# One-core graph convolution with layer norm: aggregation matmuls spread between the tiles of the next fetch on TensorE

## The diff under test

TensorE now works in slots, one for each group: the 13 tiles of the aggregate are cut into runs of 4, 3, 3 and 3, and behind each run stands one own tile of the group of the next turn. `relate` and `turn_rel` go into the slot of `u` = 0. The gathers of a group are counted by three semaphores of three each. GpSimd's `keep_pace` waits are gone; only the wait at the head of a fetch stays. ScalarE and VectorE run the same operations in another order.

```diff
-            def keep_pace(i, u, k):
-                if k in (0, 2, 4):
-                    pool.wait_ge(own_done[u], own_turns(i, u) * OWN[u] + (2 + k // 2))
...
             def fetch(i, u, odd):
                 if not is_first(i):
                     pool.wait_ge(agg_ready[u], i)
...
                 for j in range(OWN[u], GT):
-                    keep_pace(i, u, j - OWN[u])
                     pool.indirect_dma_start(
                         rows[:, u, j, :], None, x_parts,
-                        ...).then_inc(rows_in[u] if j < LATE else late_in[u], 16)
+                        ...).then_inc((rows_in[u], mid_in[u], late_in[u])[(j - OWN[u]) // 3], 16)
```

ScalarE's turn:

```diff
+                if not is_first(i):
+                    if more:
+                        narrow_sources(i + 1, 0, not odd)
+                    take_pair(i, 0, 1, odd)
+                    take_agg(i - 1, 0)
+                    if more:
+                        act_picks(i + 1, 0, 0, not odd)
+                        act_picks(i + 1, 0, 1, not odd)
                     take_pair(i, 1, 0, odd)
                 if more:
                     act_picks(i + 1, 0, 2, not odd)
+                    act_picks(i + 1, 0, 3, not odd)
+                if not is_first(i):
+                    group_indices(i, 1)
+                if more:
+                    narrow_sources(i + 1, 1, not odd)
+                if not is_first(i):
+                    take_pair(i, 1, 1, odd)
+                    take_agg(i - 1, 1)
+                if more:
+                    act_picks(i + 1, 1, 0, not odd)
+                    act_picks(i + 1, 1, 1, not odd)
+                    take_pair(i + 1, 0, 0, not odd)
+                    act_picks(i + 1, 1, 2, not odd)
+                    act_picks(i + 1, 1, 3, not odd)
                 if not is_first(i):
                     take_rel(i - 1)
                 if more:
                     group_indices(i + 1, 0)
```

VectorE's turn and TensorE's:

```diff
-                if not is_first(i):
-                    add_rel(i - 1)
+                if not isinstance(i, int) or i > 1:
+                    add_rel(i - 2)
...
+            def may_fetch(i, u):
                 if not is_first(i):
                     pe.wait_ge(pick_ready[u], (own_turns(i, u) + 1) * VPICK)
                     pe.wait_ge(act_pick_ready[u], own_turns(i, u) + 1)
                 if not isinstance(i, int) or i > 1:
                     pe.wait_ge(own_rows[1], own_turns(i, 1) * 4)
...
+            def slot(i, u, more):
+                at = window_starts(i, u)
+                may_aggregate(i, u)
+                aggregate(i, u, at, 0, OWN[u])
+                if more:
+                    may_fetch(i + 1, u)
+                    own_tile(i + 1, u, 0)
+                aggregate(i, u, at, OWN[u], MIDDLE)
+                if more:
+                    own_tile(i + 1, u, 1)
+                if u == 0 and not is_first(i):
+                    relate(i - 1)
+                aggregate(i, u, at, MIDDLE, LATE)
+                if more:
+                    own_tile(i + 1, u, 2)
+                aggregate(i, u, at, LATE, GT)
+                if more:
+                    own_tile(i + 1, u, 3)
+                if u == 0 and not is_first(i):
+                    turn_rel(i - 1)
```

More of the change, by code:

```diff
@@ L28, in gnn_resnorm @@
     OWN = (4, 4)
-    LATE = GT - 3
+    MIDDLE, LATE = GT - 6, GT - 3
+    assert MIDDLE - OWN[0] == LATE - MIDDLE == GT - LATE == 3
     assert OWN == (4, 4)
@@ L176, in gnn_resnorm @@
         xT_done, xT_taken = sem("xT_done"), sem("xT_taken")
-        gidx_ready, rows_in, late_in = sem2("gidx_ready"), sem2("rows_in"), sem2("late_in")
+        gidx_ready, rows_in, mid_in, late_in = sem2("gidx_ready"), sem2("rows_in"), sem2("mid_in"), sem2("late_in")
         first_in = sem("first_in")
@@ L245, in is_first @@
             return isinstance(i, int) and i == 0
-        def is_last(i):
-            return isinstance(i, int) and i == LAST
         def go_general(eng):
@@ L336, in _ @@
             pool.wait_ge(parts_out, 64)
-            def keep_pace(i, u, k):
-                if is_first(i):
-                    return
-                if k in (0, 2, 4):
-                    pool.wait_ge(own_done[u], own_turns(i, u) * OWN[u] + (2 + k // 2))
[L344 to L354, removed]
             def fetch(i, u, odd):
@@ L366, in fetch @@
                 for j in range(OWN[u], GT):
-                    keep_pace(i, u, j - OWN[u])
                     pool.indirect_dma_start(
                         rows[:, u, j, :], None, x_parts,
-                        bass.IndirectOffsetOnAxis(ap=gidx[:, u, j:j + 1], axis=0)).then_inc(rows_in[u] if j < LATE else late_in[u], 16)
+                        bass.IndirectOffsetOnAxis(ap=gidx[:, u, j:j + 1], axis=0)).then_inc((rows_in[u], mid_in[u], late_in[u])[(j - OWN[u]) // 3], 16)
             def turn(i, odd):
@@ L486, in turn @@
             def turn(i, odd, more=True):
-                if more and not is_first(i):
-                    narrow_sources(i + 1, 0, not odd)
                 if not is_first(i):
[L490 to L493, removed]
+                    if more:
[5 more added lines that the diff above has]
+                        act_picks(i + 1, 0, 1, not odd)
                     take_pair(i, 1, 0, odd)
[L495 to L498, removed]
                 if more:
                     act_picks(i + 1, 0, 2, not odd)
+                    act_picks(i + 1, 0, 3, not odd)
[12 more added lines that the diff above has]
+                    act_picks(i + 1, 1, 3, not odd)
                 if not is_first(i):
@@ L503, in turn @@
                 if more:
-                    act_picks(i + 1, 0, 3, not odd)
                     group_indices(i + 1, 0)
[L506 to L516, removed]
             group_loop(act, turn, last=LAST)
             turn(LAST, False, more=False)
+            take_agg(LAST, 0)
             take_agg(LAST, 1)
@@ L680, in turn @@
                 else:
+                    add_rel(i - 1)
                     add_x()
@@ L766, in _ @@
             edge_transposes(src_f, own[0:2], srcT_done)
-            def fetch_own(i, u, odd):
+            def may_fetch(i, u):
                 if not is_first(i):
@@ L777, in fetch_own, with own_tile @@
                     pe.wait_ge(own_rows[0], i * 4)
-                def product(h, b):
+            def own_tile(i, u, h):
+                if u == 1 and h == 2:
+                    pe.wait_ge(own_rows[0], (i + 1) * 4)
+                for b in range(NB):
+                    if is_first(i) and h == 0 and b < VPICK:
+                        pe.wait_ge(pick_ready[u], b + 1)
+                    elif is_first(i) and h == 0 and b == VPICK:
+                        pe.wait_ge(act_pick_ready[u], 1)
                     hot = pick[u][:, b, h * P:(h + 1) * P] if b < VPICK else code[u][:, b - VPICK, h * P:(h + 1) * P].bitcast(f8)
-                    return nc.tensor.matmul(own_slot(u, h), hot,
+                    last = nc.tensor.matmul(own_slot(u, h), hot,
                                             xp[:, b, 0:SPLIT, :].rearrange("p s d -> p (s d)"), start=(b == 0), stop=(b == NB - 1))
[L782 to L791, removed]
+                last.then_inc(own_done[u], 1)
             def window_starts(i, u):
@@ L796, in window_starts, with may_aggregate @@
                     skip_runtime_bounds_check_because="clamped when it was worked out")[1]
-            def aggregate(i, u, odd, at):
+            def may_aggregate(i, u):
                 pe.wait_ge(agg_copied[u], i * 3 + 1)
@@ L808, in aggregate @@
                     pe.wait_ge(first_in, 16 * OWN[u])
[L809 to L813, removed]
+            def aggregate(i, u, at, first, last):
+                landed = {OWN[u]: rows_in[u], MIDDLE: mid_in[u], LATE: late_in[u]}
+                for j in range(first, last):
+                    if j in landed:
+                        pe.wait_ge(landed[j], (i + 1) * 48)
                     for s in range(SPLIT):
-                        last = nc.tensor.matmul(
+                        ins = nc.tensor.matmul(
                             agg[u][:, int(j >= HALF[1]), bass.ds(at[j], KEYS)],
@@ L818, in aggregate @@
                             start=(j in HALF and s == 0), stop=(j + 1 in HALF and s == SPLIT - 1), skip_group_check=True)
-                last.then_inc(agg_ready[u], 1)
+                if last == GT:
+                    ins.then_inc(agg_ready[u], 1)
+            def slot(i, u, more):
[18 more added lines that the diff above has]
+                    turn_rel(i - 1)
             def relate(i):
@@ L837, in _ @@
             pe.wait_ge(idx_done, 2)
-            fetch_own(0, 0, False)
+            may_fetch(0, 0)
+            for h in range(OWN[0]):
+                own_tile(0, 0, h)
             pe.wait_ge(krel_cast, 1)
@@ L856, in turn @@
             def turn(i, odd, more=True):
-                if has_own(i, 1):
-                    fetch_own(i, 1, odd)
                 if is_first(i):
```

(10 more changed lines are left out.)

## The computation

```python
h = feat[src]
def step(m, rw):
    r, w_r = rw
    mask = jnp.where(etypes == r, 1.0, 0.0)
    return m + mask[:, None] * (h @ w_r), None
m, _ = jax.lax.scan(step, zeros, (jnp.arange(16), weight))
out = jax.ops.segment_sum(m, dst, num_segments=3125)
x = layernorm(x + out)
```

## Baseline

| what | value |
|---|---|
| time before, median of 3 runs | 749.97 us (749.84 to 750.89) |
| the profiled execution: its own time, its span | 749.81 us, 747.6 us |
| TensorE (PE) matmul, busy | 705.4 us, 94% |
| VectorE (DVE) busy | 605.0 us, 81% |
| ScalarE (ACT) busy | 574.3 us, 77% |
| GpSimd (POOL) busy | 540.1 us, 72% |
| chain of waits that ended last | PE 91%, of it own L780 67%, agg L815 16%, rel L828 7% |
| TensorE busy between 200 and 650 us | 446.95 of 450 us |
| longest waits of TensorE | 12.7 us for `src_f` at the start, 8.1 us for `onehot`, 4.8 us for gathers |

### One profiled run, no edit

How to read it: one execution, slowest core, us unless ns; L and a number is a source line. 1 busy time by engine, 2 the same in 40 slices (tenths; PEclk the granted TensorE clock), 3 DMA queues, 4 the chain that set the end, 5 groups by cost and what they waited for, 6 DMA issues and landing times.

```text
span 747.6 us, 26040 instructions
## 1 busy us (share of the span) xinstructions
PE 705.4 (94%) x9121; PEld 695.6 (93%) x9122; DVE 605.0 (81%) x2018; ACT 574.3 (77%) x1095; POOL 540.1 (72%) x576
## 2 busy tenths in 40 slices
PE   2599999999999999999999999999999999999975
PEld 1499999999999999999999999999999999999974
DVE  5988789778889778789778888788788787898835
ACT  6667887877877878877878878878778878878723
POOL 3777777777777777777777777777777777777760
PEclk9989999999999999999999999999999999999996
DMA  9322323222323223322323322322223223222211
GB/s 225 82 75 75 83 70 82 81 68 79 81 67 81 81 67 81 81 67 81 81 66 81 80 67 80 81 65 81 77 70 81 74 74 80 72 75 65 52 47 44
DMA packets 29422, 57.96 MB, mean 78 GB/s; under 512 B 11416, under 2 KB 11666, under 8 KB 29402
## 3 DMA queue, kind: packets, MB, share of 16 engines
q0 software_dynamic: 17984, 36.87, 19.3%
q1 hardware_dynamic: 11264, 20.41, 10.0%
q10 hardware_dynamic: 154, 0.42, 0.2%
HBM read 55.25 MB, written 2.40 MB: 77 GB/s over the span
## 4 chain that ended last, share of the span: by engine, by line
PE 91%; DVE 5%; issue 1%; DMA 1%; ACT 1%; POOLq 0%; POOL 0%; DVEq 0%; ACTq 0%
PE own L780 67%; PE agg L815 16%; PE rel L828 7%; DVE pick L551 2%; DMA x_sb<-in_x 1%; PE own L925 1%; DVE outT L659 0%; PE rel L835 0%; DMA rows<-x_parts,gidx 0%; ACT code L437 0%; DVE onehot L617 0%; DVE x_sb L693 0%; POOL rows L368 0%; DVE src_f L605 0%; DVE xp L570 0%
## 5 line engine op out<-in xcount | busy, mean ns | idle before, releaser
L368 POOL DMA_INDIRECT rows<-x_parts,gidx x558 | 530.5, 951 | 182.4 <-issue 143.5
L551 DVE TENSOR_SCALAR pick<-src_h,node 125x516 bf16<-125x516 f16 x1037 | 408.9, 472 | 21.4 <-ACT src_h L411 21.4
L780 PE MATMUL own<-xp,pick 125*128 125x192 bf16 x4148 | 386.0, 247 | 6.5 <-ACT code L437 3.4
L780 PEld LDWEIGHTS own<-xp,pick 125*128 125x128 bf16 x4148 | 347.2, 98 | 12.5 <-issue 8.9
L437 ACT ACTIVATE code<-src_h,node_off 125x516 uint8<-125x516 f16 x488 | 323.1, 722 | 7.4 <-PE own L780 5.8
L780 PE MATMUL own<-xp,code 125*128 125x192 bf16 x1952 | 201.6, 246 | 0.5 <-ACT code L437 0.5
L780 PEld LDWEIGHTS own<-xp,code 125*128 125x128 fp8e4 x1952 | 165.2, 98 | 0.7 <-ACT code L437 0.7
L447 ACT ACTIVATE rows<-own 128x384 bf16<-128x384 f32 x122 | 59.8, 490 | 128.9 <-PE own L780 125.7
L617 DVE TENSOR_SCALAR onehot<-ramp,krel 128x112 bf16<-128x112 bf16 x806 | 148.8, 261 | 0.0
L815 PE MATMUL agg<-onehot,rows 128*128 128x112 bf16 x2418 | 131.7, 214 | 12.9 <-DVE onehot L617 8.1
L815 PEld LDWEIGHTS agg<-onehot,rows 128*128 128x128 bf16 x2418 | 125.0, 99 | 15.3 <-issue 13.3
(11 more groups left out here) (67 smaller groups left out, 91.5 us busy)
## 6 DMA issues: line engine op xcount, KB each, us to landing
src_b<-in_src SPq DMA_DIRECT2D x61, 258.0 KB
rows<-x_parts,gidx POOLq DMA_INDIRECT x562, 2.5
x_parts<-xp SPq DMA_DIRECT2D x1, 728.0 KB
x_parts<-xp SPq DMA_DIRECT2D x1, 672.0 KB
out<-x_sb SPq DMA_DIRECT2D x2, 224.0 KB
x_sb<-in_x ACTq DMA_DIRECT2D x1, 364.0 KB
x_sb<-in_x SPq DMA_DIRECT2D x1, 336.0 KB
src_i<-in_src SPq DMA_DIRECT2D x1, 312.0 KB
```

The costliest lines, as they stand in the source:

```text
L368: pool.indirect_dma_start(rows[:, u, j, :], None, x_parts, bass.IndirectOffsetOnAxis(ap=gidx[:, u, j:j + 1], axis=0)).then_inc(rows_in[u] ...
L551: v.tensor_scalar(pick[u][:, b, 0:CUT * cut_width(u, odd)], src_h[u][:, :, 0:cut_width(u, odd)], node[:, b:b + 1], PICK, ALU.is_equal, ALU ...
L780: return nc.tensor.matmul(own_slot(u, h), hot, xp[:, b, 0:SPLIT, :].rearrange("p s d -> p (s d)"), start=(b == 0), stop=(b == NB - 1))
```

## Measured

Slower: a run takes 1.3% more time than it did.

| | before | changed |
|---|---|---|
| time, median | 750.13 us (749.39 to 751.09, 6 runs) | 760.2 us (758.98 to 760.61, 6 runs) |
| ratio | 1 | 1.0131, 95% interval 1.0117 to 1.0144 |
| span of the profiled execution | 747.6 us | 757.3 us |
| TensorE busy, 60 to 690 us | 625.67 us | 620.16 us |
| one turn on TensorE in the steady part | 22.54 us | 22.87 us |

A forecast was written before the change was run, and what follows sets the result against it. TensorE and GpSimd's gathers were taken to bound the kernel together. A 7 us bank stall less 1.2 us of slack gave 5.8 us, lowered to 4.5 us: 754.5 us, range 749.8 to 760, chance of slower 0.73.

The forecast's parts named there:

- Two engines bound the kernel together, and the end hangs on the last gather: Steady part: TensorE 99% busy, GpSimd's gathers unbroken; a turn of 18 gathers stays about 22.5 us, nothing brings the end forward.
- GpSimd's removed waits never held it: Between GpSimd's gathers: the gap is 0.30 us with and without the waits that the change takes out.
- only faster gathers could bring the time clearly below 750 us: GpSimd's few long gathers: if faster, 4 us at most, 746 us; chance of a faster kernel 0.07.
- An own tile now meets the copy out of its shared bank, about 0.3 us: Own tile of (i+1, 0) behind (i, 1)'s last pair: 12 matmuls between instead of 39, TensorE stalls about 0.3 us a turn.
- Behind the loop's jump the stall hides in a pause of 0.2 us that is there anyway; mean 0.23 us a turn, 7 us in all: TensorE at the loop's jump, which costs 0.2 us anyway: less stall there, mean 0.23 us, 7 us over 30 turns.
- GpSimd has 1.2 us of slack: Last fetch: aggregate (29, 1) would end at 713.5 and the fetch starts at 714.69, so 1.2 us of stall is swallowed.
- 5.8 us by the sum, taken down to 4.5: Whole kernel: 7 us of stall less 1.2 us of slack, lowered to 4.5 us because modelled ends gave the stall.
- The other side, 750 us, if the stall hides: Register loads at a slot's head hide the stall; GpSimd's unbroken stream gives 750 us, same time as before, chance 0.2.

## Review

### Why the prediction was right in kind and far too low in size

The forecast was 754.5 us with a range of 749.8 to 760; measured were 760.2 us. The main cause of the 10.1 us is that TensorE's turn grew from 22.54 to 22.87 us by two pauses: one of 0.58 us behind the loop's jump, in every second turn, and one of 0.14 us with a slow own tile (0.16 us) in the turns between, where the tile waits for a PSUM bank. The gathers of the next fetch now wait for sums that end three own tiles later in the order, in 28 turns and for 10.9 us in all, so the pauses reach the last gather, on which the end hangs. With both pauses taken away, by moving the loop's jump ahead of an own tile and by swapping two PSUM banks, the kernel took 751.06 us: 9.1 of the 10.1 us came back. Moving the jump alone gave 754.2 us, swapping the banks alone 757.93 us.

- *Two engines bound the kernel together, and the end hangs on the last gather.* Right for the kernel before. In the changed kernel TensorE alone sets the pace and the gathers wait for it. With both pauses gone the last gather is issued at 724.78 us, before at 724.68, though TensorE's turn is then shorter than before.
- *GpSimd's removed waits never held it.* Wrong by 1.2 us. Three gaps of 0.66, 0.37 and 1.06 us stand among more than 500 of 0.30 us, and are gone without the waits. The kernel before with only these waits removed takes 747.84 us, 0.9963 of before. The usual gap was read for the whole; since the gathers set the end, each longer one counts in full. With this falls the claim that only faster gathers could bring the time clearly below 750 us.
- *An own tile now meets the copy out of its shared bank, about 0.3 us.* The mechanism is there: in the turn that isn't behind the jump, TensorE loses 0.14 us ahead of the tile and 0.16 us in it, and the swap of banks removes both.
- *Behind the loop's jump the stall hides in a pause of 0.2 us that is there anyway; mean 0.23 us a turn, 7 us in all.* This step failed. The 0.2 us were read where own tiles followed the jump. In the changed kernel a load of 13 registers, 1.10 us on TensorE's sequencer, follows it at once, and the pause is 0.58 us. Before, that load ran under queued own and `relate` matmuls and cost nothing. A turn grew by 0.32 us in the mean, 9.0 us over 28 turns. The prediction had named the register loads at a slot's head only as something that hides a stall; behind the jump they are part of the larger one. Its mean does not quite follow from its terms either: 0.3 us in one turn and 0.1 us in the next make 0.2 us a turn, 6 us in all, not 7.
- *GpSimd has 1.2 us of slack.* This step failed too, by the choice of the fetch. The slack was taken from the last fetch of `u` = 1. The tighter one is the fetch of `u` = 0 ahead of it. Before, aggregate (29, 0) ended at 697.0 and the fetch began at 702.29; with three own tiles (6.2 us) moved ahead of its end it is 703.2, 0.9 us too late, and here GpSimd started 0.78 us behind the end of the aggregate. So there are 1.7 us of delay in place of 1.2 us of slack. In the profiled execution the aggregate ended at 711.77, 8.6 us later than the moved tiles alone would make it, near the 9.0 us by which 28 turns grew. 8.6 + 1.7, less 0.7 us because a long gather near the end happened to be shorter (1.42 against 2.12 us), are the 9.6 us by which the last gather came later. How much of the pauses the end would have absorbed with the sums where they were before was not isolated.
- *5.8 us by the sum, taken down to 4.5.* The step down had no row behind it and made the miss larger; the sum itself was 4.3 us short.
- *The other side, 750 us, if the stall hides.* It didn't hide. The kernel without both pauses came within 1 us of the time before (751.06 us), but 750 us is not the floor of the gathers: without GpSimd's removed waits the kernel before takes 747.84 us.

The Trainium skill, page "Runtime: NRT & Kernel Launch", section "Instruction fetch mechanics", gives about 200 ns per register for loads of registers from HBM, which is 2.6 us for 13, an estimate from that page. The load here reads a row in on-chip memory and took 1.10 us, 85 ns each: it is long too, but the page's figure does not carry over to it, and the measurement decides. No run here loads registers from HBM.

The Trainium skill, page "Advanced Engine Details and Errata", section "Control Flow Timing", gives about 108 ns for a compare-and-branch; TensorE's took 208 ns in the trace, GpSimd's 53 ns, so the trace differs and the measurement decides. Its section "Engine Queue Depths" gives TensorE a queue of 64. The trace shows that the sequencer runs ahead by a limited time: the load behind the jump was started 1.15 us before the queued matmuls ended, the load at a head without a jump some 1.5 us before. It does not show the number of entries.

### What to carry to other kernels

When work on an engine with a deep queue is reordered, look at what its sequencer must do at each new seam (register loads, jumps, waits) and at how many matmuls are queued in front of it; a load that was free behind long work becomes a pause behind a jump. When two engines run at the same rate (here 22.54 us a turn and 18 gathers of 1.25 us), there is little slack to spend: sum the rare long gaps of each, and take the slack from the tightest handover of the last turns, not from the last one. Interleaving fine pieces also shortens the distance between a PSUM bank's last write and its next; changing which bank comes first cost nothing here (own tiles stayed at 2.06 us).

### What the runs showed of the hardware

- A load of 13 registers from on-chip memory holds TensorE's sequencer for 1.09 to 1.12 us, twice a turn, in every kernel here. Started 1.15 us before the queued matmuls ended, behind a jump, it left a pause of 0.58 us; started some 1.5 us before, it left 0.05 us or none.
- In the steady part the sums and own tiles interleave at no cost away from a slot's head: 9 sums in 0.44 us (39 in 1.93 us when together) and 25 own matmuls in 2.06 us; the kernel without both pauses has the shortest turn of all, 22.44 us.
- When it really waits, GpSimd starts a gather 0.73 to 0.76 us behind the end of ScalarE's copy of row numbers, and mostly 0.82 or 0.94 us (0.78 us at the end) behind the last sums; when it doesn't, it starts 0.30 us behind its own last gather.
- Towards the end, where TensorE waited for the last gathers, its granted clock fell. In the kernel without both pauses TensorE was busy for 0.82 us between 720 and 724 us, from 724 us on the clock was 0.50 (the lower level, 1.2 GHz), and the 16 `relate` matmuls took 3.52 us. Before, it was busy for 1.94 us in the same stretch, the clock was 0.82 and 0.75 in the mean of the next two stretches of 4 us, and the `relate` matmuls took 1.94 us. Work drawn ahead leaves TensorE idler at the end; how much of the last 1.0 us above before this makes was not measured apart.
